# mLSTM intra-chunk lags: steps of one pair against steps of both pairs, and the placement of the forward decays on GpSimd

### What does this kernel compute?

```python
def step(carry, inp):
    M, n, m = carry
    qt, kt, vt, li, lf, op = inp
    m_next = jnp.maximum(lf + m, li)
    i_s = jnp.exp(li - m_next)
    f_s = jnp.exp(lf + m - m_next)
    M = f_s[:, :, None] * M + i_s[:, :, None] * (vt[:, :, None] * kt[:, None, :])
    n = f_s * n + i_s * kt
    h_raw = jnp.einsum('bij,bj->bi', M, qt)
    denom = jnp.maximum(jnp.abs(jnp.einsum('bi,bi->b', n, qt))[:, None], 1e-06)
    h = jax.nn.sigmoid(op) * (h_raw / denom)
    return ((M, n, m_next), h)
_, hs = jax.lax.scan(step, (M0, n0, m0), xs)
```

### What does the change do?

Lags 0 to 4 keep one step for each pair (10 steps). Lags 5 to 15 become one step each for both pairs (11 steps), with 138 chunks in one operation of GpSimd, VectorE and ScalarE and three matmuls of twice the columns; there are 21 steps in all. GpSimd's products of the wide steps alternate between two double buffers, so that product n waits for matmul n - 2. The forward decays, a block behind step 16 before, are dealt out: behind each product from n = 6 on come two of the chain's operations, so that the last one is behind n = 14.

```diff
--- before.py
+++ after.py
@@ -138,8 +138,6 @@
         UM = big[:, NPAIR * D * NC:].rearrange("p (a n) -> p a n", a=NPAIR)
         UMc = big[:, NPAIR * D * NC:].rearrange("p (a i c) -> p a i c", a=NPAIR, i=D)
         lagmem = big[:, NPAIR * D * NC:]
-        prod = [lagmem[:, i * SP:(i + 1) * SP] for i in range(4)]
-        term = [lagmem[:, (4 + i) * SP:(5 + i) * SP] for i in range(2)]
         rows_t = [Wt[:, i * 256:(i + 1) * 256] for i in range(2)]
         spread = [Wt[:, 512 + i * 256:768 + i * 256] for i in range(4)]
         khalf = [Wt[:, 1536 + i * 256:1792 + i * 256].rearrange("p (b h j) -> p b h j", b=2, h=2) for i in range(2)]
@@ -148,7 +146,30 @@
         INTER_BANKS = (4, 5, 0, 1, 2, 3)
         CB = 512 // (2 * L)
         IB = -(-(NC - 1) // CB)
-        NL = NPAIR * L
+        LBOTH = 5
+        LAGS = [(lag, p) for lag in range(LBOTH) for p in range(NPAIR)] + [(lag, None) for lag in range(LBOTH, L)]
+        NL = len(LAGS)
+        NSINGLE = NPAIR * LBOTH
+
+        def lag_chunks(a, p):
+
+            if p is None:
+                return a.rearrange("q a (c r) -> q (a c) r", r=L)
+            return a[:, p, :].rearrange("q (c r) -> q c r", r=L)
+
+        def lag_room(n):
+
+            lag, p = LAGS[n]
+            size = (NC if p is not None else NPAIR * NC) * (L - lag)
+            at_ = n % 4 * SP if p is not None else (n + 1) % 2 * 2 * SP
+            return lagmem[:, at_:at_ + size]
+
+        def lag_term(n):
+
+            lag, p = LAGS[n]
+            size = (NC if p is not None else NPAIR * NC) * (L - lag)
+            at_ = (4 + n % 2) * SP if p is not None else (4 + (n + 1) % 2 * 2) * SP
+            return lagmem[:, at_:at_ + size]
 
         EW = big[:, 0:ne]
 
@@ -470,13 +491,12 @@
 
             pe.wait_ge(s("gates_ev"), 3 * NGR)
             for n in range(NL):
-                lag, p = n // NPAIR, n % NPAIR
-                size = CG * (L - lag)
+                size = lag_room(n).shape[1] // NG
                 pe.wait_ge(s("lag_prod"), 3 if n == 1 else n + 1)
                 if n >= NPAIR:
                     pe.wait_ge(s("lag_read"), n - 1)
                 for k in range(NG):
-                    last = nc.tensor.matmul(PS[:, NG * p + k, 0:size], w("ones"), prod[n % 4][:, k * size:(k + 1) * size],
+                    last = nc.tensor.matmul(PS[:, NG * (n % 2) + k, 0:size], w("ones"), lag_room(n)[:, k * size:(k + 1) * size],
                                             start=True, stop=True)
                 last.then_inc(s("lag_ps"), 1)
 
@@ -992,12 +1012,10 @@
             act.wait_ge(s("iv_ready"), 1)
             act.wait_ge(s("bn_in"), 16)
             f(bns[:, :, :], bnw[:, 8:10, :], ACT.Sqrt, bias=EPS3).then_inc(s("bn_sd"), 1)
-            for n in range(NL):
-                lag, p = n // NPAIR, n % NPAIR
+            for n, (lag, p) in enumerate(LAGS):
                 if lag:
                     act.wait_ge(s("lag_w"), n - 1)
-                f(chunks(ve[:, p, :])[:, :, L - 1 - lag], chunks(WV[lag % 2][:, p, :])[:, :, L - 1],
-                  ACT.Copy).then_inc(s("lag_ve"), 1)
+                f(lag_chunks(ve, p)[:, :, L - 1 - lag], lag_chunks(WV[lag % 2], p)[:, :, L - 1], ACT.Copy).then_inc(s("lag_ve"), 1)
             act.wait_ge(s("lag_sum"), NL - NPAIR)
             act.wait_ge(s("lag_ps"), NL)
             for u in range(NPAIR * NT + 1):
@@ -1208,26 +1226,30 @@
         def _(pool):
             step = stepper(pool, "pool_step")
 
-            def forward_decays():
-
-                pool.wait_ge(s("ik_ready"), NPAIR)
-                pool.wait_ge(s("iv_ready"), 1)
-                pool.wait_ge(s("lag_prod"), NL // 2 + 1)
+            def forward_decay(r):
+
                 fc, dc = (a.rearrange("p a (c r) -> p a c r", r=L) for a in (fs, dfw))
-                step(nc.gpsimd.tensor_copy(dc[:, :, :, 0], fc[:, :, :, 0]))
-                for r in range(1, L):
+                if r == 0:
+                    pool.wait_ge(s("ik_ready"), NPAIR)
+                    pool.wait_ge(s("iv_ready"), 1)
+                    step(nc.gpsimd.tensor_copy(dc[:, :, :, 0], fc[:, :, :, 0]))
+                elif r < L:
                     step(nc.gpsimd.tensor_tensor(dc[:, :, :, r], dc[:, :, :, r - 1], fc[:, :, :, r], ALU.mult))
-                step(nc.gpsimd.tensor_copy(dend[:, :, :], dc[:, :, :, L - 1]))
-                nc.gpsimd.memset(dend[:, :, 0:1], 0.0).then_inc(s("dend_ready"), 1)
-                pool.wait_ge(s("dend_ready"), 1)
+                elif r == L:
+                    step(nc.gpsimd.tensor_copy(dend[:, :, :], dc[:, :, :, L - 1]))
+                    nc.gpsimd.memset(dend[:, :, 0:1], 0.0).then_inc(s("dend_ready"), 1)
 
             def lag_product(n):
 
-                lag, p = n // NPAIR, n % NPAIR
-                if n >= 4:
+                lag, p = LAGS[n]
+                if n > NSINGLE:
+                    pool.wait_ge(s("lag_ps"), n - 1)
+                elif n == NSINGLE:
+                    pool.wait_ge(s("lag_ps"), n - 2)
+                elif n >= 4:
                     pool.wait_ge(s("lag_ps"), n - 3)
-                nc.gpsimd.tensor_tensor(prod[n % 4][:, 0:NC * (L - lag)].rearrange("p (c r) -> p c r", r=L - lag),
-                                        chunks(q_[:, p, :])[:, :, lag:L], chunks(k_[:, p, :])[:, :, 0:L - lag],
+                nc.gpsimd.tensor_tensor(lag_room(n).rearrange("p (c r) -> p c r", r=L - lag),
+                                        lag_chunks(q_, p)[:, :, lag:L], lag_chunks(k_, p)[:, :, 0:L - lag],
                                         ALU.mult).then_inc(s("lag_prod"), 1)
 
             pool.wait_ge(s("tok_ps"), 4)
@@ -1240,8 +1262,10 @@
             lag_product(3)
             for n in range(4, NL):
                 lag_product(n)
-                if n == NL // 2:
-                    forward_decays()
+                if n >= 6:
+                    for r in range(2 * (n - 6), min(2 * (n - 5), L + 1)):
+                        forward_decay(r)
+            pool.wait_ge(s("dend_ready"), 1)
             pool.wait_ge(s("lag_read"), NL)
             pool.wait_ge(s("lag_ve"), NL)
             for p in range(NPAIR):
@@ -1432,28 +1456,32 @@
             ts(rden, rden, 1e-6, None, ALU.max).then_inc(s("den_max"), 1)
 
             dve.wait_ge(s("iv_ready"), 1)
-            for n in range(NL):
-                lag, p = n // NPAIR, n % NPAIR
-                now, was = (chunks(WV[(lag + d) % 2][:, p, :]) for d in (0, 1))
+            for n, (lag, p) in enumerate(LAGS):
+                now, was = (lag_chunks(WV[(lag + d) % 2], p) for d in (0, 1))
                 if lag:
-                    if lag >= 2:
+                    if lag == LBOTH:
+                        dve.wait_ge(s("lag_ve"), n - 2)
+                    elif lag > LBOTH:
+                        dve.wait_ge(s("lag_ve"), n - 1)
+                    elif lag >= 2:
                         dve.wait_ge(s("lag_ve"), n - 3)
-                    tt(now[:, :, lag:L], was[:, :, lag - 1:L - 1], chunks(fs[:, p, :])[:, :, lag:L],
+                    tt(now[:, :, lag:L], was[:, :, lag - 1:L - 1], lag_chunks(fs, p)[:, :, lag:L],
                        ALU.mult).then_inc(s("lag_w"), 1)
                     dve.wait_ge(s("lag_w"), n - 1)
                 dve.wait_ge(s("lag_ps"), n + 1)
-                qk = PS[:, NG * p:NG * p + NG, 0:CG * (L - lag)].rearrange("q k (c r) -> q k c r", r=L - lag)
+                size = lag_room(n).shape[1] // NG
+                qk = PS[:, NG * (n % 2):NG * (n % 2) + NG, 0:size].rearrange("q k (c r) -> q k c r", r=L - lag)
                 wv = now[:, :, lag:L].rearrange("q (k c) r -> q k c r", k=NG)
                 if lag == 0:
                     tt(chunks(hr[:, p, :]).rearrange("q (k c) r -> q k c r", k=NG), wv, qk, ALU.mult).then_inc(s("lag_read"), 1)
                     dve.wait_ge(s("lag_read"), n + 1)
                     continue
-                tm = term[n % 2][:, 0:NC * (L - lag)]
+                tm = lag_term(n)
+                if n >= 2 * NPAIR:
+                    dve.wait_ge(s("lag_sum"), n - 2 * NPAIR + 1)
                 tt(tm.rearrange("q (k c r) -> q k c r", k=NG, r=L - lag), wv, qk, ALU.mult).then_inc(s("lag_read"), 1)
                 dve.wait_ge(s("lag_read"), n + 1)
-                if n >= 2 * NPAIR:
-                    dve.wait_ge(s("lag_sum"), n - 2 * NPAIR + 1)
-                tt(chunks(hr[:, p, :])[:, :, lag:L], chunks(hr[:, p, :])[:, :, lag:L],
+                tt(lag_chunks(hr, p)[:, :, lag:L], lag_chunks(hr, p)[:, :, lag:L],
                    tm.rearrange("q (c r) -> q c r", r=L - lag), ALU.add).then_inc(s("lag_sum"), 1)
 
 
```

### What does the profiler show before the change?

One profiled execution on the slowest core, in us unless ns is written; L12 is line 12 of the kernel. 1 busy time (PEld: TensorE's weight loads), 2 busy tenths in 40 slices (PEclk: granted clock), 3 DMA queues, 4 the chain that ended last, 5 costly groups with the idle time before them and its releaser, 6 DMA issues.

```text
span 1060.0 us, 11394 instructions
## 1 busy us (share of the span) xinstructions
PE 829.7 (78%) x3735; PEld 343.4 (32%) x3735; DVE 795.8 (75%) x1051; ACT 517.5 (49%) x1021; POOL 540.6 (51%) x356
## 2 busy tenths in 40 slices
PE   7875656776946998894888888888888878888796
PEld 4442334655924333431111111112111111114353
DVE  1238899766543343379999999999999999995476
ACT  1256300175253665575555555555554444443662
POOL 0010657530010000013999999999999999983100
PEclk9998765677556899995666776665565575667998
DMA  9100000800100000001110110110110110000001
GB/s 391 42 0 0 1 0 0 174 2 1 60 0 1 2 1 1 1 6 37 43 37 11 41 43 13 31 44 15 30 44 16 28 44 18 25 1 0 1 2 43
DMA packets 20538, 33.05 MB, mean 31 GB/s; under 512 B 10111, under 2 KB 19327, under 8 KB 19455
## 3 DMA queue, kind: packets, MB, share of 16 engines
q1 hardware_dynamic: 20479, 32.32, 10.6%
HBM read 17.54 MB, written 1.20 MB: 18 GB/s over the span
## 4 chain that ended last, share of the span: by engine, by line
PE 39%; DVE 32%; issue 13%; ACT 10%; POOL 4%; SPq 1%; DMA 1%; DVEq 0%; ACTq 0%; POOLq 0%
DVE pair_arrays L1635 14%; DVE pair_arrays L1619 5%; PE PS L572 4%; PE PS L747 4%; PE PS L719 3%; PE PS L418 3%; PE PS L729 3%; PE PS L508 2%; ACT PS L907 2%; DVE pair_arrays L1441 2%; ACT token_weights L907 2%; ACT pair_arrays L907 2%; PE PS L849 2%; PE PS L479 2%; ACT big L907 1%
## 5 line engine op out<-in xcount | busy, mean ns | idle before, releaser
L1275 POOL TENSOR_TENSOR pair_arrays<-pair_arrays 128x736 f32<-128x736 f32 x192 | 332.5, 1745 | 25.7 <-DVE pair_arrays L1635 25.2
L907 ACT ACTIVATE PS<-PS,A_negative 128x368 f32<-128x368 f32 x384 | 192.1, 540 | 128.7 <-PE PS L729 128.3
L1635 DVE TENSOR_TENSOR_SCAN pair_arrays<-PS,scan_carry,pair_arrays 128x368 f32<-128x368 f32 x256 | 236.3, 967 | 0.4
L1619 DVE TENSOR_TENSOR pair_arrays<-pair_arrays,PS 128x736 f32<-128x736 f32 x144 | 129.3, 898 | 8.6 <-PE PS L719 8.5
L747 PE MATMUL PS<-pair_arrays,weights 128*32 128x368 f32 x768 | 134.6, 736 | 1.2 <-POOL pair_arrays L1275 1.1
L1229 POOL TENSOR_TENSOR big<-pair_arrays 128x1104 f32<-128x1104 f32 (+15 forms) x32 | 54.4, 1718 | 137.2 <-DVE pair_arrays L1392 71.4
L1635 DVE TENSOR_TENSOR_SCAN pair_arrays<-PS,pair_arrays 128x368 f32<-128x368 f32 x128 | 110.6, 909 | 2.7 <-ACT PS L907 2.7
L719 PE MATMUL PS<-spread_rows,token_weights 96*128 96x368 bf16 x192 | 70.3, 463 | 37.0 <-DVE pair_arrays L1619 22.9
L1283 POOL TENSOR_TENSOR pair_arrays<-pair_arrays,token_weights 128x736 f32<-128x736 f32 x48 | 84.0, 1750 | 18.4 <-DVE big L1597 18.4
L479 PE MATMUL PS<-big,weights 128*128 128x368 f32 (+15 forms) x192 | 62.7, 495 | 31.4 <-DVE big L1452 21.1
L719 PE MATMUL PS<-pair_arrays,token_weights 96*128 96x368 bf16 x192 | 66.0, 437 | 26.9 <-DVE pair_arrays L1619 21.3
(11 more groups left out here) (191 smaller groups left out, 1218.0 us busy)
## 6 DMA issues: line engine op xcount, KB each, us to landing
big<-in_x SPq DMA_DIRECT2D x4, 2048.0 KB, 17.1
big<-decay_rows SPq DMA_DIRECT2D x4, 1104.0 KB, 15.6
spread_rows<-pair_arrays SPq DMA_DIRECT2D x96, 46.0 KB, 1.9
pair_arrays<-pair_arrays SPq DMA_DIRECT2D x96, 46.0 KB, 1.9
spread_rows<-big SPq DMA_DIRECT2D x48, 46.0 KB, 1.9
pair_arrays<-big SPq DMA_DIRECT2D x48, 46.0 KB, 1.9
weights<-in_wts SPq DMA_DIRECT2D x1, 2172.5 KB, 17.9
big<-in_wexp SPq DMA_DIRECT2D x1, 1536.0 KB, 7.0
```

What stands on the lines that cost most here:

```text
L907: return nc.scalar.activation(o, i, fn, **kw)
L1275: nc.gpsimd.tensor_tensor(hcbuf[t % NRING], hbuf[t % NRING], c4(seg).unsqueeze(1).to_broadcast([128, 2, G]), ALU.mult).then_inc(s("hc_read ...
L1619: tt(bx[t % NRING], b4(seg).unsqueeze(1).to_broadcast([128, 2, G]), PS[:, 2:4, 0:G], ALU.mult).then_inc(s("b_used"), 1)
L1635: nc.vector.tensor_tensor_scan(hbuf[t % NRING][:, h, :], PS[:, 4 + 2 * (t % 2) + h, 0:G], bx[t % NRING][:, h, :], carry[:, a:a + 1] if k e ...
```

### How long did it take before?

| | |
|---|---|
| time before, median of 3 runs | 1056.93 us (1052.85 to 1057.18) |
| span of the profiled execution | 1060.0 us |
| VectorE (DVE) busy | 795.8 us (75%), 1051 instructions |
| TensorE (PE) busy | 829.7 us (78%), 3735 matmuls |
| GpSimd (POOL) busy | 540.6 us (51%), 356 instructions |
| ScalarE (ACT) busy | 517.5 us (49%), 1021 instructions |
| lag steps on VectorE, from the first (L1448) to the last (L1456) | 122.40 to 214.96 us of the span |

### Did it help?

The edit saved 0.85% of the run time.

| | before | after |
|---|---|---|
| time, median of 7 runs | 1057.18 us (1052.85 to 1060.84) | 1048.27 us (1046.89 to 1053.01) |
| span of the profiled execution | 1060.0 us | 1051.2 us |
| lag stage on VectorE, first operation to last | 122.40 to 214.96, 92.56 us | 121.94 to 208.78, 86.84 us |
| of it lags 0 to 4 | 40.25 us | 44.01 us |
| of it lags 5 to 15 | 52.31 us | 42.83 us |

The ratio is 0.9915, 95% interval 0.9891 to 0.9939: 8.9 us less. Between the two profiled executions, both slower than the median of their kernel, the difference is 8.8 us, and 5.7 of it lie in the lag stage. The stage is made up of a gain of 9.5 us in the wide lags and a loss of 3.8 us ahead of them, where VectorE's instructions are the same as before.

The account below looks back on a forecast made before the run. The prediction took VectorE to set the pace of the lag stage. Merging 5.3 us plus the removed wait 4.2 us minus 0.5 us for new small waits gave 9.0 us less, so 1048 us, range 1042 to 1055.

Parts of the forecast that it names:

- Merging saves fixed time: VectorE in lags 5 to 15: 33 of 66 operations go, each merged one saving 0.16 us, together 5.3 us.
- The wait behind the block of decays goes: Lags 5 to 15: VectorE's 4.22 us wait for TensorE, behind GpSimd's forward decays, should go, a gain of 4.2 us.
- new small waits: Where wide steps begin and end in the lag stage: about 0.5 us subtracted from the gain, an estimate.
- The decays fall into idle time of GpSimd and cost nothing: Lag stage: forward decays, two at a time, fall into idle time of GpSimd, which runs steps ahead; no cost subtracted.
- The stages behind just start earlier: Behind the lag stage: the 9.0 us saved are all on the path, and later stages only start earlier.
- The way to a slower time: Wide lags: GpSimd sets the pace, 6.4 against 5.4 us, slowing VectorE 0.3 us a step; near 1063 us, slower 0.05.

### Why the prediction came out, and where one of its steps failed

The main cause of the gain: VectorE sets the pace of the lag stage, whose end starts everything behind it, and the stage shrank from 92.56 to 86.84 us (from 92.80 to 86.77 in a second pair of profiles). Merging takes 5.1 us out of it and waits that are gone 5.6 us, and VectorE's operations, held up more by GpSimd, give 4.7 us back. The wide steps alone, with the decays back in one block, bring nearly all of it: the stage takes 87.14 us. With 5.8 us of idle copies put behind the shorter stage the program was back at 0.9988 of the time before (0.9968 to 1.0009), against 0.9915 and 0.9934 without them, so without the shorter path through the lags no gain clear of noise is left. It is not the whole of the gain: 5.7 of the 8.8 us between the two profiles lie in the stage. And the program's times alone would not have shown which part did it: the wide steps alone gave 0.992 (0.990 to 0.994) with a stage 5.4 us shorter, and the dealing-out alone 0.9932 (0.9905 to 0.9959) with one only 2.5 us shorter.

**Merging saves fixed time: right, and of the right size.** The prediction took 0.16 us for each of 33 operations, 5.3 us. Three times the time of VectorE's operations with an input in PSUM, which GpSimd does not slow here, is 66.0 us before and 60.9 after: 5.1 us.

**The wait behind the block of decays goes: right, and more than predicted.** Predicted were 4.2 us, with 0.5 us given back in new small waits. None came, and three waits of 0.4 to 0.5 us at the narrow end of the lags went as well: 5.6 us.

**The decays fall into idle time of GpSimd and cost nothing: wrong.** This is the step that failed. GpSimd did have the time and never made VectorE wait for a product again. But a VectorE operation with two inputs in SBUF that falls into one of GpSimd's products is done only after that: one sum over 897 columns took 3.88 us beside a product of 3.48 us, and the same sum 1.09 us with GpSimd idle. With the change this slowing is 22.9 us instead of 18.2, 4.7 us more, and lags 0 to 4, whose instructions on VectorE are unchanged, went from 40.25 to 44.01 us (43.73 with narrow steps and the decays dealt out). The decays pay as well: 755 ns each behind the last product, 971 ns in the block before, 1,458 ns dealt out. The Trainium skill, "SBUF — State Buffer", section "Who interferes with whom", states that a VectorE instruction with two SBUF inputs contends with a GpSimd instruction that reads SBUF, and that the ports they share are an exclusive lock; the trace agrees, with 3.88 against 1.09 us, and with 1.74 us for 1,518 columns where one input is in PSUM.

Three more kernels show what that step is worth, by lag stage (us; the slowing is the time of the two SBUF operations beyond that of the PSUM operation, the wait that for TensorE's sums):

| steps | decays | merged and plain time | slowing | wait | lag stage |
|---|---|---|---|---|---|
| narrow | block (before) | 68.6 | 18.2 | 6.1 | 92.56 |
| narrow | dealt out | 68.6 | 20.5 | 1.3 | 90.10 |
| wide | block | 63.5 | 13.9 | 9.9 | 87.14 |
| wide | dealt out (the change) | 63.5 | 22.9 | 0.6 | 86.84 |
| wide | behind the last product | 63.5 | 16.8 | 0.0 | 80.24 |

(Plain time: three times the PSUM line, and 2.6 us for the two operations of lag 0.) Wide steps alone bring 5.4 us and the dealing-out alone 2.5 us; on top of the wide steps it brings 0.3 us. With wide steps the block costs 9.3 us of waiting, and dealing out turns these into 9.0 us of slowing; why the wait is longer than the 4.22 us before was not tested. With the decays behind the last product the stage takes 80.24 us, so beside the lags they cost 6.6 to 6.9 us either way (4.7 us against a third profile of the change's lags, 84.96 us, in the kernel with the idle copies). The kernel with the decays behind the last product was no faster than the change (0.9928, 0.9905 to 0.9951), since the first state scan then waited 6.53 us for the decays' transfer. About 2.5 us of the differences in lags 0 to 4 are a matter of how instructions happen to meet: two kernels with the same instructions up to there took 39.93 and 42.55 us.

**The stages behind just start earlier: not quite.** In the profiles they took 842.4 us instead of 845.0, and 842.5 and 844.6 in the repeats. Most of this is one place where TensorE, with the same instructions, is granted 0.50 of its clock before and 0.90 with the change, 5.28 against 2.74 us for eight matmuls; 0.5 is 1.2 GHz and 1.0 is 2.4 GHz. This is no property of the wide steps: the same eight took 2.74 us with narrow steps and dealt decays, and 5.27 us with wide steps and the decays behind the last product. Nor does the kernel before always have the lower mean clock: in one series of 13 executions six had 0.742 to 0.746 over the program and a median of 1057.1 us, and seven 0.724 to 0.730 and 1059.3 us. All six kernels have the same program behind the lags, and there they spread from 837 to 845 us (the one with the copies counted from their end, the one with late decays less its wait), with narrow steps at 841.8 and 845.0 and wide ones on both sides of that. So the 2.6 us can't be put down to the wide steps; what sets them was not settled.

So the forecast of 1048 us met 1048.27 us, and that closely by luck, as the sum did not come out by its terms: of the 9.0 us promised in the lag stage 5.7 came, as 4.7 us of slowing stood in no term of it and 1.9 us of waiting more than foreseen went; 0.5 us ahead of the lags and 2.6 us behind them, which no term stood for, made up the rest in the profile. The second comparison of the same two kernels, 0.9934 (0.9918 to 0.9951), is 7 us and lies nearer to what the lag stage gave.

The way to a slower time that the prediction named (GpSimd becomes the pace, and slows VectorE besides) was half right: VectorE's SBUF operations were slowed, by 4.7 / 21 = 0.22 us a step where 0.3 were put, but GpSimd never became the pace; even with two decays behind each product the products lay ready, and TensorE waited for VectorE, 4.36 us ahead of the sums of lag 7.

### What carries over to other kernels?

Idle time of GpSimd beside a VectorE that does operations with two SBUF inputs is not free: price work put there by up to the whole length of each GpSimd instruction that such an operation may meet (3.88 us instead of 1.09 beside a product of 3.48), and look for a stretch where VectorE works from PSUM or waits. To see the price, compare operations of VectorE over the same columns with an input in PSUM and without. Before calling a gain explained, split the profile into the part ahead of the change, the stage and the part behind; here a third of the profiled gain lay outside the stage.

### What was not expected of the hardware?

The same matmuls at the start of the program run at different speeds in different executions. TensorE's matmuls of the tokenizer from 11 to 18 us, before, then with narrow steps and dealt decays; columns: count, duration ns min/median/max, first and last start in us, form:

```profile
L418 PE MATMUL PS<-big,token_weights x8: 593/1061/1221, 11.9 to 18.0; 128*128 128x512 f32 x8
```

```profile
L418 PE MATMUL PS<-big,token_weights x15: 592/592/697, 11.8 to 17.9; 128*128 128x512 f32 x15
```

The same work, 100 us ahead of anything that was changed, runs at 1,061 ns a matmul in the one and 592 ns in the other (medians), and the lag stage begins at 122.40 and 119.15 us. All eight profiles go this way: from 11 to 20 us these matmuls take 826 to 881 ns on average in five of them, where the lags begin at 121.57 to 122.49 us; 696 ns in one, 120.51 us; and 602 ns in two, 119.14 and 119.15 us. The granted clock reads 1.00 from 10 to 18 us in all of them, so what slows the matmuls is not shown. Three microseconds of 1050 are thus decided ahead of the lags; the size of the gain here is only three times that.
